# A stack of four graph blocks: six sets of attention probabilities turned by VectorE and through DRAM, beta as one number, a new order of calls

**Profile.** One profiled execution on the slowest core, in us unless ns is written; L12 is line 12 of the kernel. 1 busy time (PEld: TensorE's weight loads), 2 busy tenths in 40 slices (PEclk: granted clock), 3 DMA queues, 4 the chain that ended last, 5 costly groups with the idle time before them and its releaser, 6 DMA issues. The chain is left out here.

```text
span 405.7 us, 9390 instructions; the slowest of 8 cores (402.5 to 405.7 us)
## 1 busy us (share of the span) xinstructions
PE 387.7 (96%) x3192; PEld 358.9 (88%) x3192; DVE 291.0 (72%) x1070; ACT 232.5 (57%) x721; POOL 199.8 (49%) x303
## 2 busy tenths in 40 slices
PE   6999999999999999999999999999999999999980
PEld 6989999889998899999988899998999999999860
DVE  1464769559678778887898979868665646467786
ACT  3368995785723734241738888758774363453452
POOL 2200250731355744755476672361863453475786
PEclk9799999999999999999999999999999999999996
DMA  5896044002300000301006303011000000000012
GB/s 180 236 141 160 2 100 143 2 1 61 101 17 3 2 0 2 116 2 58 2 3 116 34 29 101 19 59 60 2 2 2 10 3 2 15 2 20 2 55 82
DMA packets 14931, 19.74 MB, mean 49 GB/s; under 512 B 1058, under 2 KB 14884, under 8 KB 14884
## 3 DMA queue, kind: packets, MB, share of 16 engines
q1 hardware_dynamic: 14736, 19.14, 18.6%
q10 hardware_dynamic: 148, 0.00, 0.0%
HBM read 17.57 MB, written 1.57 MB: 47 GB/s over the span
## 5 line engine op out<-in xcount | busy, mean ns | idle before, releaser
L1229 ACT ACTIVATE probs<-scores,neg_max 128x128 f32<-128x128 f32 x192 | 74.4, 393 | 13.2 <-DVE neg_max L1768 12.8
L103 PE MATMUL psum<-high,hT_low 128*128 128x384 f32 x192 | 69.7, 363 | 0.0
L104 PE MATMUL psum<-low,hT_high 128*128 128x384 f32 x192 | 64.7, 337 | 0.0
L105 PE MATMUL psum<-high,hT_high 128*128 128x384 f32 x192 | 64.6, 337 | 0.0
L1768 DVE CUSTOM_DVE_ANT_0 scores<-psum,edge_bias 128x128 f32<-128x128 f32 x192 | 43.0, 285 | 7.4 <-issue 4.3
L103 PE MATMUL psum<-xT_high,low 128*128 128x256 f32 x144 | 42.7, 296 | 0.4 <-DVE xT_low L1732 0.4
L103 PE MATMUL psum<-hT_high,low 128*128 128x256 f32 x144 | 41.9, 291 | 0.6 <-DVE hT_low L1942 0.6
L2743 POOL TENSOR_TENSOR y_vareps<-y_meanvar,ln_eps 128x1 f32<-128x1 f32 x32 | 10.7, 334 | 63.6 <-DVE y_meanvar L1846 63.5
L2777 POOL TENSOR_TENSOR z<-z,gain 128x384 f32<-128x384 f32 x28 | 28.5, 1022 | 26.5 <-DVE z L1936 17.0
L1260 ACT ACTIVATE x<-y,y_shift,y_rstd 128x384 f32<-128x384 f32 x30 | 21.0, 704 | 34.6 <-POOL y_shift L2750 34.4
L104 PE MATMUL psum<-xT_low,high 128*128 128x256 f32 x144 | 40.7, 283 | 0.0
(11 more groups left out here) (154 smaller groups left out, 1117.7 us busy)
## 6 DMA issues: line engine op xcount, KB each, us to landing
out_dram<-x SPq DMA_DIRECT2D x8, 192.0 KB, 1.9
x<-in_x_dram SPq DMA_DIRECT2D x1, 1152.0 KB, 13.8
raw<-in_L_gnn_WlT_dram SPq DMA_DIRECT2D x2, 576.0 KB, 9.2
raw<-in_L_gnn_WsT_dram SPq DMA_DIRECT2D x2, 576.0 KB, 7.1
raw<-in_L_gnn_WrT_dram SPq DMA_DIRECT2D x2, 576.0 KB, 4.6
raw<-in_L_gnn_W_leftT_dram SPq DMA_DIRECT2D x2, 576.0 KB, 4.7
raw<-in_L_gnn_W_rightT_dram SPq DMA_DIRECT2D x2, 576.0 KB, 4.9
raw<-in_L_gnn_W_linT_dram SPq DMA_DIRECT2D x2, 576.0 KB, 4.5
```

The costliest lines, as they stand in the source:

```text
L103: pe.matmul(out, sl, mh, start=(i == 0), stop=False)
L104: pe.matmul(out, sh, ml, start=False, stop=False)
L105: last = pe.matmul(out, sh, mh, start=False, stop=(i == n - 1))
L1229: ins = act.activation(core.probs[:, g, pos, :], core.scores[:, g, pos, :], ACT.Exp, scale=-1.0, bias=core.neg_max[:, g, pos:pos + 1], acc ...
```

**Starting point.**

- time, median of 3 runs (range): 407.62 us (407.39 to 408.37)
- span of the profiled execution, slowest core (all cores): 405.7 us (402.5 to 405.7)
- TensorE busy: 387.7 us (96%), 3192 matmuls
- VectorE busy: 291.0 us (72%)
- ScalarE busy: 232.5 us (57%)
- GpSimd busy: 199.8 us (49%)
- DMA: 19.74 MB, mean 49 GB/s
- mean granted TensorE clock, die 0 and die 1: 0.989 and 0.981

**Computes.**

```python
q, k, v = heads(x @ Wq + bq), heads(x @ Wk + bk), heads(x @ Wv + bv)
scores = einsum('bhqd,bhkd->bhqk', q, k) / sqrt(32) + beta * adj
scores = where(adj > 0, scores, -9e15)
probs = softmax(scores)                      # 12 x 128 x 128 of each graph
out = einsum('bhqk,bhkd->bhqd', probs, v)
x = layernorm(x + out)                       # block 0
x = layernorm(x + digcn(x, adj))             # block 1, 2 layers
x = layernorm(x + attention2(x, adj))        # block 2, 12 heads
x = layernorm(x + relation_gcn(x, adj))      # block 3, 2 layers
```

**Change tried.** Three things change. First, for the six graphs of pairs 1 to 3 (the second to the fourth), in block 0 alone, the 12 heads are laid out in SBUF as 4 blocks of 12 x 32 columns. VectorE transposes each square of 32 x 32 in one instruction, SyncE stores the result in DRAM and loads it back in four transfers that exchange the blocks, in runs of 1536 bytes. `transpose_probs` and `probs_out` of these graphs are gone. `turn_probs` writes into `scores`, so the next pair's `score_max` waits for the store. Second, beta is loaded as one number, and TensorE spreads it over the partitions in `turn_small_rows`, which comes after two calls of the first projection. Third, the warm-up matmuls go from 6, 3 and 8 to 12, 2 and 10, x of the second pair has a load of its own, and nearly all calls of all engines stand in a new order.

```diff
+EXCHANGED = [(1, 0), (1, 1), (2, 0), (2, 1), (3, 0), (3, 1)]
+def exchanges(k, g):
+    return sum(1 for n in EXCHANGED if n[1] == g and n[0] <= k)
+def turns(k, g, b):
+    return sum(3 for n in range(2 * k + g) if (n // 2, n % 2) not in EXCHANGED) + b + 1
+def blocks(tile, g):
+    return tile[:, g, :, :].rearrange("p h t -> p (h t)").rearrange("p (b h r) -> p b h r", b=HC, h=H)
+def head_of(tile, k, g, pos):
+    return blocks(tile, g)[:, :, pos, :] if (k, g) in EXCHANGED else tile[:, g, pos, :]
...
+    def part_probs(k, g):
+        sp.wait_ge(core.probs_turned[g], exchanges(k, g))
+        sp.dma_start(spare[g, :, :], core.scores[:, g, :, :].rearrange("p h t -> p (h t)")).then_inc(
+            core.probs_parted[g], 16)
+    def join_probs(k, g):
+        sp.wait_ge(core.probs_parted[g], 16 * exchanges(k, g))
+        parts = spare[g, :, :].rearrange("(a i) (b n) -> b i a n", a=HC, b=HC)
+        for b in range(HC):
+            sp.dma_start(blocks(core.probs, g)[b * HD:(b + 1) * HD, :, :, :].rearrange("p a h r -> p a (h r)"),
+                         parts[b, :, :, :]).then_inc(core.probs_joined[g], 16)
...
-WARM_UPS = 6, 3, 8
+WARM_UPS = 12, 2, 10
...
     def heads_product(k, g):
-        pe.wait_ge(core.pT_ready, 6 * k + 3 * g + 3)
+        if (k, g) in EXCHANGED:
+            pe.wait_ge(core.probs_joined[g], 16 * HC * exchanges(k, g))
+        else:
+            pe.wait_ge(core.pT_ready, turns(k, g, 2))
...
     def score_max(k, g, i):
+            if exchanges(k - 1, g) > 0:
+                dve.wait_ge(core.probs_parted[g], 16 * exchanges(k - 1, g))
-            dve.tensor_tensor_reduce(out=core.scores[:, g, pos, :], in0=ps[:, i, c * P:(c + 1) * P],
-                                     in1=core.edge_bias[:, g, :], ...
+            dve.tensor_tensor_reduce(out=head_of(core.scores, k, g, pos),
+                                     in0=like_head(ps[:, i, c * P:(c + 1) * P], k, g),
+                                     in1=like_head(core.edge_bias[:, g, :], k, g), ...
...
+    def turn_probs(k, g):
+            dve.wait_ge(core.probs_ready, 6 * k + 3 * g + 3)
+        flat = "p h t -> p (h t)"
+        dve.transpose(core.scores[:, g, :, :].rearrange(flat), core.probs[:, g, :, :].rearrange(flat)).then_inc(
+            core.probs_turned[g], 1)
...
-        act.dma_start(core.beta[:, :], row(a["L0_gnn_beta"], 1)).then_inc(core.small_rows_loaded, 16)
+        act.dma_start(core.beta[:, :], a["L0_gnn_beta"].rearrange("(o n) -> o n", o=1)).then_inc(core.small_rows_loaded, 16)
...
     def turn_small_rows():
+        mm = pe.transpose(ps[:, SMALL_BANK, 2 * CH:2 * CH + 1], core.beta[:, :].broadcast_to([1, P]), ident[0:1, 0:1])
```

More of the change, by code:

```diff
@@ L471, in store_graph @@
         sp.dma_start(out_view[:, n:n + 1, :], core.x[:, n:n + 1, :]).then_inc(core.out_stored, 16)
+    load_first(0)
     load_x(0, 0, 1)
-    load_first(0)
     load_x(1, 1, 2)
+    load_first(2)
     load_first(1)
-    load_first(2)
     load_matrix(1)
+    load_matrix(2)
     load_adj(0, 0, 2)
-    load_matrix(2)
+    load_v_bias(1)
+    load_adj(1, 2, 8)
+    load_x(2, 2, 4)
+    load_matrix(3)
     load_v_bias(0)
-    load_x(2, 2, 8)
-    load_adj(1, 2, 8)
+    load_matrix(4)
     load_rows1(0)
+    load_x(3, 4, 8)
+    load_matrix(5)
     load_rows1(1)
[L486 to L489, removed]
+    part_probs(1, 0)
     load_o_bias()
+    join_probs(1, 0)
+    part_probs(1, 1)
+    join_probs(1, 1)
+    part_probs(2, 0)
+    join_probs(2, 0)
+    load_matrix(7)
+    load_matrix(6)
+    part_probs(2, 1)
+    join_probs(2, 1)
+    load_matrix(8)
+    part_probs(3, 0)
     load_adjT(0)
+    join_probs(3, 0)
     load_adjT(1)
-    load_matrix(6)
-    load_matrix(7)
-    load_matrix(8)
+    part_probs(3, 1)
+    join_probs(3, 1)
+    load_matrix(10)
     load_matrix(9)
-    load_matrix(10)
     load_matrix(11)
+    load_matrix(13)
     load_matrix(12)
-    load_matrix(13)
     load_matrix(14)
+    load_matrix(16)
     load_rows3(0)
@@ L911, in tensor_program @@
     linear(2, 0, 1, 0)
+    linear(2, 0, 1, 1)
+    similarity(3, 0, 0)
+    transpose_delta(0, 1, 1)
     linear(0, 1, 1, 2)
[L913 to L919, removed]
+    linear(1, 1, 0, 0)
     linear(2, 0, 1, 2)
     transpose_delta(2, 0, 1)
+    context(0, 1, 1)
+    linear(1, 1, 0, 1)
+    similarity(1, 1, 0)
+    transpose_h(1, 1, 1)
+    context(2, 0, 1)
+    transpose_delta(3, 0, 0)
+    linear(1, 1, 0, 2)
+    similarity(1, 1, 1)
+    linear(3, 0, 0, 0)
     heads_product(3, 1)
-    similarity(1, 1, 0)
+    transpose_delta(1, 1, 0)
+    linear(3, 0, 0, 1)
     turn_heads(3, 1)
[L925 to L931, removed]
+    linear(3, 0, 0, 2)
+    context(1, 1, 0)
+    linear(1, 1, 1, 0)
+    linear(1, 1, 1, 1)
     transpose_h(3, 0, 1)
-    linear(1, 1, 0, 2)
+    linear(1, 1, 1, 2)
+    transpose_h(2, 1, 0)
+    transpose_x(4, 0)
+    context(3, 0, 0)
     similarity(3, 0, 1)
-    transpose_x(4, 0)
-    similarity(1, 1, 1)
-    linear(3, 0, 0, 2)
     linear(3, 0, 1, 0)
[L939 to L942, removed]
     linear(3, 0, 1, 1)
-    context(1, 1, 0)
+    linear(3, 0, 1, 2)
     transpose_delta(3, 0, 1)
-    linear(3, 0, 1, 2)
-    linear(1, 1, 1, 1)
-    linear(1, 1, 1, 2)
     transpose_delta(1, 1, 1)
+    linear(2, 1, 0, 0)
+    linear(2, 1, 0, 1)
     transpose_x(4, 1)
-    linear(2, 1, 0, 0)
     context(3, 0, 1)
-    linear(2, 1, 0, 1)
+    transpose_h(2, 1, 1)
     similarity(2, 1, 0)
@@ L1360, in scalar_program @@
     q_out(0, 2)
-    exponentials(0, 0, 0)
     x_high(1, 0)
     x_high(1, 1)
+    exponentials(0, 0, 0)
     exponentials(0, 0, 1)
@@ L1366, in scalar_program @@
     exponentials(0, 1, 0)
+    q_out(1, 0)
     probs_out(0, 0, 0)
     probs_out(0, 0, 1)
+    q_out(1, 1)
     probs_out(0, 0, 2)
-    q_out(1, 0)
-    q_out(1, 1)
     exponentials(0, 1, 1)
+    exponentials(0, 1, 2)
     heads_copy(0, 0)
-    exponentials(0, 1, 2)
-    q_out(1, 2)
     probs_out(0, 1, 0)
@@ L1497, in scalar_program @@
     exponentials(4, 0, 2)
-    h_out(3, 1, 1)
-    x_high(5, 0)
+    normalise(10)
     normalise(11)
     exponential(3, 1, 1)
+    x_high(5, 0)
+    x_high(5, 1)
     split_high(12)
-    x_high(5, 1)
+    split_high(13)
+    probs_out(4, 0, 0)
+    probs_out(4, 0, 1)
     exponentials(4, 1, 0)
@@ L1506, in scalar_program @@
     q_out(5, 0)
+    exponentials(4, 1, 2)
+    probs_out(4, 0, 2)
+    normalise(12)
+    out_high(4, 0)
     q_out(5, 1)
-    normalise(12)
-    exponentials(4, 1, 2)
     q_out(5, 2)
-    probs_out(4, 0, 0)
-    probs_out(4, 0, 1)
-    probs_out(4, 0, 2)
-    out_high(4, 0)
-    split_high(13)
     normalise(13)
-    normalise(14)
+    split_high(14)
     exponentials(5, 0, 0)
@@ L1545, in scalar_program @@
     probs_out(5, 1, 2)
-    exponentials(6, 0, 0)
     x_high(7, 0)
@@ L1549, in scalar_program @@
     out_high(5, 1)
+    m_high(4, 0, 0)
+    exponentials(6, 0, 0)
     exponentials(6, 0, 1)
-    m_high(4, 0, 0)
     exponentials(6, 0, 2)
     exponentials(6, 1, 0)
-    exponentials(6, 1, 1)
     q_out(7, 0)
@@ L1557, in scalar_program @@
     q_out(7, 2)
+    split_high(15)
+    exponentials(6, 1, 1)
     exponentials(6, 1, 2)
-    split_high(15)
-    normalise(18)
     m_high(4, 0, 1)
     m_high(4, 0, 2)
+    normalise(18)
     linear_copy3(4, 0, 0)
-    normalise(19)
     probs_out(6, 0, 0)
+    exponential3(4, 0, 0)
+    exponential3(4, 0, 1)
     probs_out(6, 0, 1)
     probs_out(6, 0, 2)
-    split_high(16)
-    exponential3(4, 0, 0)
+    normalise(19)
+    delta_out(4, 0, 0)
     linear_copy3(4, 0, 1)
-    exponential3(4, 0, 1)
-    delta_out(4, 0, 0)
     out_high(6, 0)
+    probs_out(6, 1, 0)
     h_high3(5, 0, 0)
-    probs_out(6, 1, 0)
     h_high3(5, 0, 1)
+    delta_out(4, 0, 1)
     probs_out(6, 1, 1)
@@ L1585, in scalar_program @@
     normalise3(4, 0, 0)
+    normalise3(4, 0, 1)
     m_high(5, 0, 0)
     m_high(5, 0, 1)
-    normalise3(4, 0, 1)
-    split_high(17)
     m_high(5, 0, 2)
-    relu(4, 0)
-    linear_copy3(5, 0, 0)
-    exponentials(7, 1, 1)
-    out_high(6, 1)
-    exponentials(7, 1, 2)
-    probs_out(7, 0, 1)
+    exponentials(7, 1, 1)
+    exponentials(7, 1, 2)
+    linear_copy3(5, 0, 0)
+    out_high(6, 1)
+    probs_out(7, 0, 1)
+    relu(4, 0)
+    relu(4, 1)
     probs_out(7, 0, 2)
-    relu(4, 1)
-    h_high3(4, 1, 0)
+    probs_out(7, 1, 0)
+    linear_copy3(5, 0, 1)
     normalise(20)
-    probs_out(7, 1, 0)
+    exponential3(5, 0, 0)
     out_high(7, 0)
     probs_out(7, 1, 1)
-    exponential3(5, 0, 0)
+    h_high3(4, 1, 0)
+    h_high3(4, 1, 1)
     probs_out(7, 1, 2)
-    h_high3(4, 1, 1)
     exponential3(5, 0, 1)
-    normalise(21)
-    linear_copy3(5, 0, 1)
     delta_out(5, 0, 0)
+    out_high(7, 1)
+    m_high(4, 1, 0)
     delta_out(5, 0, 1)
     h_high3(6, 0, 0)
-    out_high(7, 1)
-    m_high(4, 1, 0)
+    normalise(21)
+    h_high3(6, 0, 1)
+    normalise3(5, 0, 0)
+    normalise3(5, 0, 1)
+    linear_copy3(6, 0, 0)
     m_high(4, 1, 1)
     m_high(4, 1, 2)
+    relu(5, 0)
+    relu(5, 1)
     split_high(18)
```

(336 more changed lines are left out.)

917 lines of the change are left out of this document (406 added, 511 removed).

**After the run.** The kernel now needs 2.8% more time.

| | before | after |
|---|---|---|
| time, median (range) | 407.5 us (405.6 to 408.4) | 418.78 us (418.28 to 419.69) |
| ratio, 95% interval | | 1.028 (1.025 to 1.031) |
| spans of the eight cores | 402.5 to 405.7 us | 410.0 to 417.1 us |
| TensorE matmuls | 3192 | 3135 |
| DMA | 19.74 MB | 29.19 MB |

A forecast was written before the change was run, and what follows sets the result against it. TensorE was taken to bound the kernel, busy 387.7 of 405.7 us. From 407.6 us, 9.9 for transposes and 1.5 for the start came off and 2.5 of new waiting was added: 398.7 us, range 395.0 to 403.5.

The forecast's parts named there:

- What leaves TensorE's queue comes off the span: Pairs 2 to 4: 72 transposes leave TensorE, which hardly waits until the tail, so 9.9 us come off.
- 2.5 us of new waiting in all: All six exchanges: TensorE's new waiting for exchanged probabilities, allowed at 2.5 us in total.
- The first exchange as the tightest: First exchange: turn ends near 52 us, probabilities back at 61 to 64, TensorE asks near 59.
- Later exchanges have more work before them: Exchanges after the first: more TensorE work before them, inside the 2.5 us allowed for all new waiting.
- The strided heads as free: Matmuls, exponentials and score maxima: reading or writing heads at a stride costs nothing.
- VectorE's extra 10.6 us as the way to a slower kernel: Six exchanges 2.5 us late, VectorE's 11 us more delaying evictions: 15 us added, 411 us; slower by over 0.3%: 0.07.
- The start, 1.5 us: Kernel start: twelve opening warm-ups close the gap before the second x, may bring full clock earlier; 1.5 us gained.

**Why the prediction was wrong.**

**The main cause is the new order of calls in blocks 2 and 3, which the change does not touch otherwise.** Given to the kernel before alone, from about 210 us on, it made it 11.6 us slower (419.1 us against 407.5). Taken out of the changed kernel it gave back 6.4 us (412.4 us), and out of the changed kernel without its exchange 7.8 us (407.0 against 414.8 us). TensorE's lost time behind 200 us was 10.3 us before and 18.3 us after. (Lost time is the time from each matmul's start to the next one's beyond what that shape takes undisturbed, summed.) One part of it is a single load: block 3's first W_lin was queued behind a later matrix and six row loads, was issued at 259.7 us and not at 248.7, and ScalarE waited 4.9 us for it. Moving that load alone ended ScalarE's wait and gave back about 2 us, within the spread of three executions. Another part is on VectorE: with the new late order three of nine additions of 128 x 384 that took 0.55 us before took 1.30 to 1.36 us, each beside a GpSimd operation that stood elsewhere before. How far they delay the kernel, and which of the other moved calls cost the rest, wasn't tried.

The balance, each line the difference of two measured kernels:

| step | us |
|---|---|
| transposes of the six graphs left out, nothing in their place | -4.0 |
| new start and new order of blocks 0 and 1 | +3.5 |
| new order of blocks 2 and 3 | +7.8 |
| six turns by VectorE | +1.0 |
| store and loads | +3.0 |
| sum, from 407.5 to 418.8 us | +11.3 |

Against the forecast of 398.7 us the kernel took 20.1 us too many. Rounded, they are made up of 5.9 from the transposes (4.0 off, not 9.9), 5.0 from the start and the early order (3.5 lost, not 1.5 gained), 7.8 from the late order, which had no term, and 1.5 from the exchange (4.0, not 2.5). The turns' 1.0 us is smaller than the spread of either kernel, and the other small terms carry an uncertainty of about 1 us. The sizes depend on what stands beside them: the late order cost 7.8 us without the exchange, 6.4 with it and 11.6 in the kernel before; the exchange cost 4.0 us beside the new late order and 5.4 beside the old one (412.4 against 407.0 us).

Point by point:

- **"What leaves TensorE's queue comes off the span": the step that failed for the gain.** 9.9 us of transposes were forecast off and 10.0 us left. With them merely left out of the kernel before, 4.0 us came off (403.5 us), because TensorE lost 6.2 us more between 20 and 200 us. The transposes had filled time in which results of VectorE and ScalarE were being finished: that kernel has new waits for `delta`, `v` and `neg_max`, 0.9, 0.8 and 0.6 us. They are a part of the 6.2 us; for the rest this reading is argued and not shown. A share of 96% said that TensorE hardly waited; it did not say how soon before it the others were ready.
- **"2.5 us of new waiting in all": the step that failed for the loss, a term far too small.** It was worked out for the first exchange alone. The new order of calls outside the exchange got no term, though the change reorders nearly all calls: outside the first 20 us TensorE's lost time rose from 4.6, 3.4 and 6.9 us (20 to 200, 200 to 300, behind 300) to 17.6, 9.4 and 8.9 us, which is 21.0 us more where 2.5 were allowed.
- **The first exchange as the tightest: right in its place, and its wait alone was as long as was allowed for all.** On the slowest core the turn ended at 51.2 us (52 forecast), the data were back at 63.1 (61 to 64), TensorE arrived at 60.3 (59) and waited 2.8 us. In the timeline of the kernel after:

```profile
49.38 1.78 DVE L1822 STREAM_TRANSPOSE scores<-probs 128x1536 f32<-128x1536 f32 x1
...
51.19 0.33 SPq L505 DMA_DIRECT2D exchanged_probs<-scores  x1
...
56.56 1.75 SPq L513 DMA_DIRECT2D probs<-exchanged_probs  x4
...
63.17 1.02 PE L680 MATMUL psum<-probs,v 128*32 128x128 f32 x24 [2.83 <-DMA probs<-exchanged_probs]
```

- **"Later exchanges have more work before them": right for three of five.** The third and the sixth were late too: on the slowest core their last loads landed at 84.95 and 150.49 us, and the products that had waited 0.8 and 1.0 us for them began at 85.04 and 150.58. That makes 4.6 us of waiting there, besides the clock that fell behind the first wait on four of the eight cores (below), which had no term either. All transfers together cost 3.0 us.
- **The strided heads as free: right.** ScalarE's exponentials took 396 ns in the mean against 393, VectorE's score maxima 285 ns in both kernels.
- **VectorE's extra 10.6 us as the way to a slower kernel: the cause was wrong.** The strongest way to a slower kernel was said to be six late exchanges and a loaded VectorE, with 411 us. One exchange was late by more than 1 us, and with the turns kept and the transfers left out the turns cost 1.0 us in all; the direction came true by a cause that the prediction did not name.
- **The start, 1.5 us: right in its direction, and too small.** The clock was 1.00 at 12 us, and the loss in the first 20 us fell by 4.2 us (6.2 to 2.0); seven more warm-ups, 14 records of 0.127 us, took 1.8 us of it back, which leaves 2.4 us; no run has the start's gain by itself. In the kernel before only some cores had the slow start: core 4 ran at 0.50 from 10 to 14 us, cores 1 and 2 at 1.00 from 6 to 14 us. But the loads of the start are part of the order too: with the calls of the kernel before they made VectorE wait 9.6 us for bias rows, and the kernel took 415.6 us.

**What to carry to other kernels.**

A written order of calls on five engines is one object: price every list that the diff reorders, also in stages that the named change doesn't touch, by asking for each load and each VectorE or ScalarE result how long ahead of TensorE it is ready. Work taken from an engine that hardly waits need not come off in full; the quick test is to leave the work out with nothing in its place, and here it said 4.0 and not 9.9 us. And when a change comes with a new order, run that order without the change, and the change without the order, before blaming either.

**What the runs showed of the hardware.**

- A wait of TensorE can cost more than its own length. On core 6 the 2.8 us for the first exchange was followed by a granted clock of 0.50, that is 1.2 in place of 2.4 GHz:

```profile
62.00:64.00 2.00, 0.83 (x24) 0.62 (x24) 0.00 (x0) 0.00 (x0) 0.00 (x0) 0.93 0.80 326
64.00:66.00 2.00, 2.00 (x13) 1.88 (x9) 0.56 (x1) 1.77 (x8) 0.00 (x0) 0.50 0.03 10
```

  On core 0, with 2.4 us for the same wait, it stayed at 1.00:

```profile
62.00:64.00 2.00, 2.00 (x24) 1.85 (x16) 0.69 (x2) 1.72 (x8) 0.00 (x0) 1.00 0.08 31
```

  The clock fell on cores 2, 3, 6 and 7 (waits of 2.4 to 3.7 us) and not on cores 0, 1, 4 and 5 (1.9 to 2.4 us); the first four ended at 414.4 to 417.1 us, the others at 410.0 to 413.8 us. With the old order back from 215 us on, and the exchange kept, it shows more plainly: the cores whose clock fell at about 62 us ended at 408.6 to 411.0 us, the three whose clock stayed at 1.00 at 404.5 to 406.5 us, and without the exchange no clock fell there and all ended at 403.0 to 404.6 us. Cores 0 and 4 of that kernel with the exchange:

```profile
62.00:68.00 6.00, 6.00 (x42) 5.62 (x43) 1.67 (x3) 4.44 (x22) 0.00 (x0) 0.50 0.60 160
```

```profile
62.00:68.00 6.00, 6.00 (x64) 5.63 (x64) 4.60 (x27) 5.82 (x26) 0.00 (x0) 1.00 0.64 133
```

  The length of the wait alone does not decide: core 7 of that run waited 3.3 us and kept 1.00. The Trainium skill, "TensorE: Matmul & The Clock Gate", Part 1, says that the clock is set by how busy the array has been recently. The trace agrees in the main: the clock fell behind the idle stretch on four of the eight cores.
- On the slowest core a store of 768 KB landed in 3.3 to 6.7 us and a load of 192 KB in 2.8 to 6.3 us; the first two stores, at 51 and 58 us, took 5.4 and 6.7 us, the other four 3.3 to 3.6 us. The Trainium skill, "DMA: Bandwidth & Descriptors", section "Anatomy of one DMA", gives about 2.0 us and the bytes at 436 GB/s for transfers that GpSimd issues, and not SyncE as here; by that an estimate of the store is 3.8 us, and the trace agrees roughly for the four later ones.
- VectorE's addition of 128 x 384 took 0.55 us in the mean of nine in the kernel before and 1.30 to 1.36 us in three of nine with the new late order, each time begun within 0.1 us behind a GpSimd operation of 1.00 us on 128 x 384 (at 231.0, 379.1 and 396.4 us) and ended about 0.4 us after it. Where both began at 377.7 us it was the other way round: the addition took 0.55 us, and GpSimd's `z<-z,shift` 1.42 us, where its median is 1.01 us.
- VectorE's transpose turned 128 x 1536 f32 in 1.77 us, in squares of 32 x 32 only, as the Trainium skill, "VectorE: DVE Perf Modes", section "The three transpose paths", says; hence the transfers, which cost 3.0 us against the 1.0 us of the turns.
